# A two-layer sequence kernel: the border between two batches becomes part of the batch loop, and one ScalarE copy changes its place

**Trace summary.** The page is one execution under the profiler, slowest core; times in us unless marked ns, Lnnn a source line. Parts: engine busy times, 40 slices in busy tenths (PEclk is TensorE's granted clock), DMA queues, the critical chain, the costliest instruction groups (busy, mean ns, idle before and its releaser), DMA issues. The chain is left out here.

```text
span 9721.5 us, 117814 instructions
## 1 busy us (share of the span) xinstructions
PE 6382.0 (66%) x30080; PEld 3898.8 (40%) x30080; DVE 7453.1 (77%) x17236; ACT 5431.5 (56%) x11120; POOL 4247.0 (44%) x2383
## 2 busy tenths in 40 slices
PE   5675756567567675666757757575675776756667
PEld 3454234352344523444235542353433444234442
DVE  6887768877588776888758877587875887768876
ACT  3555646456456564555645656464564565645656
POOL 4564046550456504555036650454513665045640
PEclk7777978779778797777877879777787787977778
DMA  0000100001000010000100001000010000100001
GB/s 25 5 6 2 70 18 5 5 2 70 18 5 6 2 70 18 5 5 2 70 18 5 6 2 70 18 6 5 2 70 18 6 6 2 70 18 5 6 15 61
DMA packets 99505, 198.41 MB, mean 20 GB/s; under 512 B 7552, under 2 KB 24320, under 8 KB 98560
## 3 DMA queue, kind: packets, MB, share of 16 engines
q1 hardware_dynamic: 98688, 189.50, 5.5%
HBM read 113.98 MB, written 75.50 MB: 19 GB/s over the span
## 5 line engine op out<-in xcount | busy, mean ns | idle before, releaser
L890 POOL TENSOR_SCALAR big<-big,limit 128x256 f32<-128x256 f32 (+6 forms) x896 | 2359.5, 2633 | 2135.4 <-DVE limit L1101 2135.4
L716 ACT ACTIVATE sign<-big,guess 128x256 bf16<-128x256 f32 (+6 forms) x2688 | 2185.3, 816 | 463.2 <-DVE guess L1048 268.3
L496 PE MATMUL banks<-kT,qT 128*128 128x512 f32 (+3 forms) x3072 | 1499.9, 620 | 901.2 <-DVE firsts L993 553.8
L529 PE MATMUL banks<-v,probT 128*128 128x64 f32 x9216 | 1369.1, 305 | 703.3 <-ACT probT L735 703.3
L529 PEld LDWEIGHTS banks<-v,probT 128*128 128x128 f32 x9216 | 1346.6, 227 | 772.4 <-ACT probT L735 528.4
L893 POOL TENSOR_TENSOR big<-big 128x256 f32<-128x256 f32 (+6 forms) x896 | 1445.7, 1613 | 74.8
L1297 DVE TENSOR_REDUCE nmax<-banks 128x1 f32<-128x1024 f32 x1024 | 1216.3, 1215 | 210.5 <-PE banks L626 203.0
L804 ACT ACTIVATE big<-banks,nmax 128x1024 f32<-128x1024 f32 x1024 | 1128.6, 1113 | 237.9 <-PE banks L639 189.1
L496 PEld LDWEIGHTS banks<-kT,qT 128*128 128x128 f32 x3072 | 616.2, 233 | 1516.3 <-DVE firsts L993 616.0
L735 ACT ACTIVATE probT<-banks 128x512 f32<-128x512 f32 (+3 forms) x1536 | 687.4, 486 | 899.2 <-PE banks L516 898.0
L752 ACT ACTIVATE spread<-mean_var 128x7 f32<-128x7 f32 x128 | 26.6, 208 | 1964.0 <-DVEq L1035 1964.0
(11 more groups left out here) (129 smaller groups left out, 7864.2 us busy)
## 6 DMA issues: line engine op xcount, KB each, us to landing
big<-q_stack SPq DMA_DIRECT2D x128, 256.0 KB
big<-k_stack SPq DMA_DIRECT2D x128, 256.0 KB
w<-in_w SPq DMA_DIRECT2D x32, 832.0 KB, 4.5
q_stack<-big SPq DMA_DIRECT2D x64, 256.0 KB, 2.5
k_stack<-big SPq DMA_DIRECT2D x64, 256.0 KB, 3.0
q_stack<-rope SPq DMA_DIRECT2D x64, 256.0 KB, 5.8
k_stack<-work SPq DMA_DIRECT2D x40, 256.0 KB, 7.2
x_in<-in_x SPq DMA_DIRECT2D x8, 1024.0 KB, 7.8
```

Of the source, the lines that this page charges most:

```text
L496: nc.tensor.matmul(score[s_slot(*use)][:, a:e], qT[:, h // 2, i * P:(i + 1) * P], kT[:, h % 2, a:e], start=True, stop=(e < n))
L529: last = nc.tensor.matmul(pv[j % 2][:, i * DH:(i + 1) * DH], probT[:, i % 2, m, :], v1[:, j // GH % 2, m, :], start=(m == 0), stop=(m == i))
L716: nc.scalar.activation(sign[:, n % 2, 0:(i + 1) * P], xs(j, i), ACT.Sign, bias=guess[:, j % 2, m, i:i + 1], accum_out=signs[:, j % 2, m, i ...
L890: nc.gpsimd.tensor_scalar(tile(rest, i), xs(j, i), limit[:, j % 2, i:i + 1], REMOVED, ALU.is_gt, ALU.mult).then_inc(over_ready, 1)
```

**Timings so far.**

| | before |
|---|---|
| time, median of 3 runs | 9783.87 us (9742.09 to 9823.52) |
| time of the profiled execution | 9723.28 us, its span 9721.5 us |
| TensorE busy | 6382.0 us (66%) |
| VectorE busy | 7453.1 us (77%) |
| ScalarE busy | 5431.5 us (56%) |
| GpSimd busy | 4247.0 us (44%) |
| granted TensorE clock, mean | 0.79 |

**Computes.**

```python
# layer 1, 16 query heads, 4 key/value heads, 64 channels a head
n = layernorm(x)
q, k, v = n @ Wq.T, n @ Wk.T, n @ Wv.T              # split in heads
q, k = rope(q), rope(k)
scores = q @ k.T / 8, causal
threshold = the 64th largest score of each row
weights = softmax(scores where scores >= threshold)
x = x + (weights @ v) @ Wo.T
# layer 2, 16 heads of 16 channels; softmax runs over the queries of a key
n = layernorm(x)
q, k, v = n @ Wq2, n @ Wk2, n @ Wv2
attn = softmax(einsum('bqd,bkd->bkq', q, k) / 16, axis=-1)
z = einsum('bkq,bkv->bqv', attn, v) @ Wo2
z = l2_normalize(z) @ Wff
x = x + gelu(l2_normalize(z))
```

**Modification.** The loop body no longer is one batch. It begins in the middle of a batch's heads (slot 6) and ends in the middle of the next batch's (slot 5), with a part ahead of the loop and one behind it; the loop runs 7 times. What closed a batch is laid into the next batch's slots: the output projection in slot 0, its copies and squares in slot 1, the first L2 scaling and transposes in slots 2 and 3, Wff in slots 3 and 4, the second norm, GELU, addition and the copy of x into acc in slot 5. What opened a batch is laid into the batch ahead of it: statistics of x in slot 11, its normalization and transposes in slots 12 and 13, the projections and rotations of its first group in slots 13 to 16. z lies in xn, its transposed form in shared, a second xnT lies in probT, and the store reads xn in place of acc. Apart from that, ScalarE copies the transposes of a head's last tile (i = 7) behind the second count of the slot, no longer ahead of it. What is computed is the same.

```diff
-def early(j):
+def early(j, again=True):
     g, h = divmod(j, GH)
     if h == 0 and GH <= j < HEADS:
         return [("q", g, 1, n) for n in range(2)]
-    if h == 0 or g + 1 >= HKV:
+    if h == 0 or j >= HEADS or g + 1 >= HKV + again:
         return []
-    return [[("q", g + 1, 0, n) for n in range(2)], [("k", g + 1, n) for n in range(2)],
-            [("v", g + 1, n) for n in range(2)]][h - 1]
+    out = [[("q", g + 1, 0, n) for n in range(2)], [("k", g + 1, n) for n in range(2)],
+           [("v", g + 1, n) for n in range(2)]][h - 1]
+    return out + [("q", HKV, 1, n) for n in range(2)] if j == HEADS - 1 else out
...
+SPLIT = 6
+LAST_AT = 3
+NORM_AT = 12
...
+FORE, AFT = range(SPLIT), range(SPLIT, HEADS + 2)
...
+        z = xn
+        squares = sb("squares", [P, ST, D], BF16)
+        xnT2 = probT[:, :, :, :].rearrange("p a t q -> p (a t q)").rearrange("p (c s) -> p c s", c=DC)
...
         @block.tensor
...
-                project_keys(0)
-                project_queries(0, 0)
-                scores(0)
-                project_queries(0, 1)
-                project_values(0)
-                for j in range(HEADS + 2):
+                before = t.part == "loop" and not t.aft
+                if not t.aft:
+                    scores(0)
+                for j in js:
                     if 1 <= j <= HEADS:
                         flags(j - 1)
                     if j + 1 < HEADS:
                         scores(j + 1)
+                    if j == 0 and before:
+                        before_out()
                     if 1 <= j <= HEADS:
                         turn_probs(j - 1, 0)
                         turn_probs(j - 1, 1)
                     project_early(j)
+                    if j == LAST_AT and before:
+                        before_last()
                     if 1 <= j <= HEADS:
                         values(j - 1, 0)
                         for i in range(2, ST):
                             turn_probs(j - 1, i)
                             values(j - 1, i - 1)
                         values(j - 1, ST - 1)
+                    if j == NORM_AT and t.part != "end":
+                        turn_norm1(t)
+                    if j == LAST_AT - 1 and before:
+                        before_turned()
                     if j > GH and j % GH == 1:
                         project_out(j // GH - 1)
...
+            first = Turn("pre", 0, False)
+            turn_norm1(first)
+            heads(first, -1, "intro")
+            heads(first, 0, FORE)
+            with pe.Fori(0, B - 1) as b:
+                heads(Turn("loop", b, True), b, AFT)
+                second(Turn("loop", b, True), b)
+                heads(Turn("loop", b, False), b + 1, FORE)
+            final = Turn("end", B - 1, True)
+            heads(final, B - 1, AFT)
+            second(final, B - 1)
+            heads(Turn("end", B - 1, False), B, "out")
 
         @block.scalar
...
                     if j < HEADS:
                         act.wait_ge(var_ready, per_head(b, j) + 1)
                         nc.scalar.activation(spread[:, LT], mean_var[:, LT, 1], ACT.Sqrt).then_inc(spread_ready, 1)
+                        if j == NORM_AT and t.part != "end":
+                            deviation(t, "norm1")
+                        if j == 2 and before:
+                            before_norm(0)
+                        if j == LAST_AT + 2 and before:
+                            before_norm(1)
                         count(j, 0)
+                    if j == 1 and before:
+                        before_copied("out2", 0)
                     if j >= 2:
                         take_some(j - 2, range(2))
...
+                    if j == LAST_AT + 1 and before:
+                        before_copied("last", 2)
                     if j >= 2:
-                        take_some(j - 2, range(2, ST))
+                        take_some(j - 2, range(2, ST - 1))
                     if j < HEADS:
                         count(j, 1)
+                    if j >= 2:
+                        take_some(j - 2, range(ST - 1, ST))
+                    if j == LAST_AT and before:
+                        take_turned(znT, t, "last", znT_ready)
+                    if j == NORM_AT + 1 and t.part != "end":
+                        take_turned(xnT, t, "norm1", xnT_ready)
                     if j > GH and j % GH == 2:
                         take_o1(j // GH - 1)
+                    if j == LAST_AT + 2 and before:
+                        before_gelu()
                     if 1 <= j <= HEADS:
                         exponentials1(j - 1)
+                    if j == 1 and before:
+                        before_squares(0)
+                    if j == LAST_AT + 1 and before:
+                        before_squares(1)
                     if j < HEADS:
                         count(j, 2)
...
         @block.gpsimd
...
                     take_off(j, range(FIRST, ST))
+                    if j == LAST_AT + 2:
+                        if before:
+                            before_added()
+                        take_x()
...
         @block.vector
...
                     if j < HEADS:
                         first_guess(j)
+                    if j == 2 and before:
+                        before_inverse(0)
+                    if j == LAST_AT + 2 and before:
+                        before_inverse(1)
+                    if j == NORM_AT and t.part != "end":
+                        dve.wait_ge(stored, b * 16 + ONE)
+                        hold(dve)
+                        normalize(x_in, t, "norm1", (1,))
...
                     if j < HEADS:
                         third_guess(j)
+                    if j == NORM_AT - 1 and t.part != "end":
+                        dve.wait_ge(x_loaded, b * 16 + 32)
+                        hold(dve)
+                        normalize(x_in, t, "norm1", (0,))
```

More of the change, by code:

```diff
@@ L92, in slot_scores @@
         out += [("scores", j + 1, i) for i in range(ST)]
-    out += early(j)
+    if j == 0 and before:
+        out += [("out2", n) for n in range(2)]
+    out += early(j, again)
+    if j == LAST_AT and before:
+        out += [("last", n) for n in range(2)]
     if j > GH and j % GH == 1:
@@ L96, in slot_scores @@
     return out
[L99 to L126, removed]
+def slot_turns(j, again=True, before=False):
+    out = []
+    if 1 <= j <= HEADS:
+        out += [("probs", j - 1, i, u) for i in range(ST) for u in range(TUSES[i])]
+    if j == NORM_AT and again:
+        out += [("norm1", u) for u in range(T_SEQ)]
+    if j == LAST_AT - 1 and before:
+        out += [("last", u) for u in range(T_SEQ)]
+    if j > GH and j % GH == 1:
+        out += [("o1", j // GH - 1, u) for u in range(OT)]
+    return out
@@ new lines, with over @@
+SPLIT = 6
+LAST_AT = 3
+NORM_AT = 12
+FIRSTS = [("scores", 0, i) for i in range(ST)]
+TAIL2 = [("out2", n) for n in range(2)] + [("last", n) for n in range(2)]
+MIDDLE = [("raw", u) for u in range(N_RAW)] + [("v2", n) for n in range(2)]
+INTRO = [("k", HKV, n) for n in range(2)] + [("q", HKV, qc, n) for qc in range(2) for n in range(2)]
+INTRO += [("v", HKV, n) for n in range(2)]
+def over(js, f, *more):
+    return [u for j in js for u in f(j, *more)]
+FORE, AFT = range(SPLIT), range(SPLIT, HEADS + 2)
@@ new lines, with __init__, place, before @@
+class Order:
+    def __init__(self, pre, aft, fore, end, weight=lambda use: 1):
+        loop = aft + fore
+        self.fore = set(fore)
+        self.lists = {"pre": pre, "loop": loop, "end": end}
+        self.at = {part: {u: k for k, u in enumerate(uses)} for part, uses in self.lists.items()}
+        self.weight = weight
+        self.n_pre, self.n_loop = len(pre), len(loop)
+        self.w_pre, self.w_loop = sum(map(weight, pre)), sum(map(weight, loop))
+        assert self.n_loop % 2 == 0
+    def place(self, t, use):
+        if t.part != "pre" and t.aft and use in self.fore:
+            return self.at["loop"][use] - self.n_loop
+        return self.at[t.part][use]
+    def before(self, t, use):
+        k = self.place(t, use)
+        return k if t.part == "pre" else self.n_pre + t.it * self.n_loop + k
+    def slot(self, t, use):
+        return (self.place(t, use) + (0 if t.part == "pre" else self.n_pre)) % 2
+    def in_slot(self, t, use):
+        k = self.place(t, use)
+        return k // 2 if t.part == "pre" else t.it * (self.n_loop // 2) + (self.n_pre + k) // 2
+    def done(self, t, use, more):
+        k = self.place(t, use) + more
+        if t.part == "pre":
+            return sum(map(self.weight, self.lists["pre"][:k])) if k >= 0 else k
+        base = self.w_pre + t.it * self.w_loop
+        if k >= 0:
+            return base + sum(map(self.weight, self.lists[t.part][:k]))
+        return base - sum(map(self.weight, self.lists["loop"][k:]))
@@ new lines @@
+@dataclass
+class Turn:
+    part: str
+    it: object
+    aft: bool
+S_ORDER = Order(INTRO + FIRSTS + over(FORE, slot_scores),
```

(174 more changed lines are left out.)

410 lines of the change are left out of this document (224 added, 186 removed).

**After the run.** Run time went down by 3.7%.

The changed kernel takes 9440.72 us (median of 4 runs, 9425.42 to 9453.53), the kernel before in the same session 9803.69 us (9742.09 to 9850.88). The ratio is 0.9633, 95% interval 0.9573 to 0.9692: 363 us less, inside the range, 121 us above the predicted 9320 us.

The account below looks back on a forecast made before the run. The prediction took the border for a serial chain and the head slots as bound by VectorE (322.9 of 390 us busy). From 9784 us it took 380 us for borders and 80 us for tile 7: 9320 us, range 9160 to 9480 us.

Parts of the forecast that it names:

- The border: Between two batches: first scores reach VectorE 84 us sooner at each of 7 borders; less 30 us charged, 380 us in all.
- The price in the heads: In head slots that VectorE bounds: moved work on VectorE, ScalarE and TensorE costs 30 us a border.
- the prediction's 16 us: VectorE's added head work per border: six rotations of 1.23 us, x's norm, first L2 scaling, less what falls into waits.
- Tile 7 behind the second count: In the heads: VectorE waits less for the second count; a third of near 230 us counted, 80 us.
- the two terms: Over the whole kernel: 380 us from the borders and 80 us from tile 7's later copies, both subtracted from 9784 us.
- one table load of ScalarE a border: In the heads: a table load, with GELU's 3.3 us, within some 20 us that ScalarE gains.

Follow-up runs that it names:

- second trace: The changed kernel run once more, unaltered, on another chip as base for later kernels: 9395.67 us beside 9741.45 us of the kernel before, ratio 0.9664.

**Why the prediction was right in its range, and where its sum missed.**

**The border: right.** The prediction took 84 us off each of 7 borders, because rotated keys and queries would be ready when the last exponential ends. The stretch between the end of that exponential and VectorE's first score tile fell from 86.5 to 3.2 us, and the stretches from a batch's last head to the next batch's first lost 83.6 us each, 585 us in all. This is the main cause of the measured 363 us. With this part of the change alone, and ScalarE's copy of tile 7 in its old place, the kernel took 9434.6 us against 9808.1 us (ratio 0.9619, interval 0.9597 to 0.9642): 374 us, where the prediction had 380 us.

**The price in the heads: about right in size, made up otherwise.** The prediction charged 30 us a border for the moved work. Two readings of the border's part alone differ: the 585 us of the traces less the 374 us that the timed medians gained leave 211 us, 30 us a border; but in the traces slots 0 to 14 grew by 257 us, 37 us a border. The trace of the kernel before is of an execution 80 us faster than its median, so the runs can't tell 30 from 37. In the whole changed kernel the traces have 284 us, about 41 us a border: 144 us of VectorE's busy time and 140 us of its waits. Statistics and normalization of x and the first L2 scaling account for 98 us of it, 14 us a border; the prediction's 16 us also held six rotations, which add nothing to these slots (195 us before, 192 us after): two left slot 0 as two came into slot 14, and the other four lie between a batch's last head and the next batch's first, before as after. The costliest single place was slot 4, which grew from 52.3 to 62.8 us (60.5 us with the border's part alone): ScalarE's copies of the product by Wff waited 5.11 and 2.43 us for TensorE's 8.9 us of matmuls, ahead of the copies and the second count for which VectorE waits. With the product and the output projection cut to one matmul a PSUM slot and the copies to a quarter, slot 4 took 55.2 us and the kernel 51 us less (9345.1 against 9395.7 us). The output projection lies in slot 0, where TensorE is idle, as the prediction said: slots 0 to 2 were the same to 0.1 us with and without most of it.

Moving that product within the slot didn't shrink the slot: with TensorE's matmuls by Wff behind the values, VectorE waited 11.22 us for the flags in place of 9.59 us for the count, and slot 4 stayed at 63 us. That kernel took 9410.0 us, ratio 0.9584; whether it is faster than the changed kernel wasn't measured side by side.

**Tile 7 behind the second count: near its size by itself, wrong as a term of the sum.** ScalarE copies the transposes of a head's last tile later, so that VectorE gets its count sooner. The prediction counted 80 us for it, a third of the 230 us that VectorE waits for counts (265.6 us by the whole trace). In the kernel before, this part alone gave 84 us (9723.7 against 9808.1 us, ratio 0.9908, interval 0.9888 to 0.9929). On top of the border's part it gave nothing that the runs resolve: 0.9619 without it, 0.9633 and 0.9664 with it in two sessions, intervals that overlap. That is the step that failed: the two terms were added, 380 + 80 = 460 us, and 363 us came. The three ratios show the size: 0.9619 times 0.9908 would have been 0.9531, about 9343 us from the 9803.7 us of the first session; measured were 9440.7 us. So the time fell inside the stated range (9160 to 9480 us) only because the range had room for one of the two terms to vanish, which is luck for the mechanism behind that term: of the 121 us between forecast and result, 97 us are what the two terms together fell short, 20 us the kernel before, slower in the session of the result than when it was forecast from, and the rest is rounding.

Where it went: with the border's part in both kernels, the late copies took 135 us from the waits for counts (300.6 to 165.7 us) and put 124 us into waits for flags (the found rows of each tile, which TensorE hands to VectorE; 9.5 to 133.7 us) and 55 us into waits for the attention output. TensorE's clock isn't the cause: at nearly the same mean granted clock in slots 0 to 14, 0.762 and 0.761, the flags' wait was 9.5 us with the border's part alone and 122.6 us in the changed kernel's second trace. The last values of a head need those copies, and flags and output projection stand behind the values in TensorE's order. The border's part puts its own transposes, 3.46 us in slot 3, between those values and the flags. In the kernel before, the late copies make slots 3 and 13 only 0.8 and 0.6 us longer (45.5 to 46.3 us, 44.2 to 44.8 us); with the border's part it is 3.9 and 4.2 us (46.8 to 50.7 us, 47.9 to 52.1 us). With the copies early again in slots 3 and 13 alone, slot 3 fell from 50.7 to 45.6 us, slot 13 from 52.1 to 49.1 us, and the kernel by 28 us (9367.8 against 9395.7 us). So the crossing in two slots is shown for 28 of the some 97 us that the sum missed.

**One more cost, seen in the traces but not isolated.** VectorE's masking of the probabilities, the same 1024 instructions, took 977.8 us before, 1013.2 us with the border's part alone, 1038.1 us with tile 7 alone and 1055.5 us with both. In slots 0 to 14 it is 78 of the 144 us of busy time that the changed kernel adds, work that the prediction's price did not name. The section on the hardware shows what the long ones have in common.

**Open.** The rest of the gap isn't settled, and neither is how the kernel before gains 84 us by the late copies: the trace of that kernel shows 161 us less waiting for counts, but 121 us more for flags and 58 us more for the attention output, and its profiled execution was the slowest of its four. TensorE's granted clock may have a part that isn't separated: three of those four runs had a mean of 0.788 to 0.790 and took 9718 to 9726 us, while the kernel before had 0.783 to 0.787 on that chip.

**What to carry to other kernels.**

A serial chain between two iterations is worth its whole length times the borders when its steps can be laid into the neighbouring iterations: here 86.5 us became 3.2 us, and the same steps cost 30 to 37 us in slots where VectorE was the busy engine. A step moved onto an engine that isn't the bottleneck still costs most of its time (6.9 us in slot 4, for 8.9 us of matmuls and the copies behind them) if that engine's queue has, behind it, something for which the bottleneck waits; look for a slot where the queue is empty (slot 0 here), not for one where the engine's mean share is low. Two gains that act on the same queue order (here values, then flags) can't simply be added; each is tried alone and both together.

**What the runs showed of the hardware.**

The masking instruction reads two operands in SBUF. In the second trace of the changed kernel, with GpSimd idle, its form of 1024 columns takes 1.27 us in each of 21 cases. When it begins during a TENSOR_SCALAR of GpSimd it takes the same 1.26 to 1.27 us (24 cases); when it begins during a TENSOR_TENSOR of GpSimd, which reads two operands in SBUF as well, it takes 2.06 us in the mean of 83 cases. In the trace of the kernel before there are 45 such cases, with 1.78 us: 0.70 us of GpSimd's instruction were left in their mean and VectorE's took 0.51 us more; in the 70 of the 83 behind which GpSimd goes on with a TENSOR_SCALAR it is 0.97 us and 0.78 us. In both groups VectorE's instruction becomes longer by what is left of GpSimd's, less 0.19 us. Such a case, timelines of GpSimd and VectorE:

```profile
1415.99 1.81 POOL L1066 TENSOR_TENSOR big<-big 128x768 f32<-128x768 f32 x1
...
1416.48 2.40 DVE L1389 SCALAR_TENSOR_TENSOR big<-big,thr 128x1024 f32<-128x1024 f32 x1
```

1.32 us of GpSimd's instruction were left, and VectorE's took 1.13 us longer than 1.27 us. The change altered none of these instructions, only when they meet. The Trainium skill, "SBUF — State Buffer", section "Who interferes with whom", says that a VectorE instruction with two SBUF inputs contends with a GpSimd instruction that reads SBUF, and that the later one blocks until the first ends. The trace agrees where GpSimd's TENSOR_TENSOR comes first. It does not where GpSimd's TENSOR_SCALAR comes first, which reads SBUF too and cost VectorE nothing here; the measurement decides. The other way round TENSOR_SCALAR does wait: GpSimd's form of 768 columns takes 2.85 us alone and 3.69 us in the mean of the 79 cases in which it begins during a masking, with 0.97 us of the masking left. So the meetings slow GpSimd as well.

The loop's return now lies in the middle of the heads, ahead of slot 6, and VectorE shows it there as idle time that nothing releases, 3.20 to 3.43 us in 6 of 7 turns (the wait of nbias on issue, 19.8 us). Before, the return lay in a border where VectorE waited for x anyway.

The prediction charged the heads one table load of ScalarE a border, and it is there: the loads, 1283 ns each, are 231 in slots 0 to 14 against 224 before, one more a border, for GELU in slot 5. The kernel as a whole has 7 fewer, 265 against 272, since each stretch from a batch's last head to the next batch's first has two less.
